# Projection turns at two places of each half, and a prologue that splits from PSUM and fills the first stacks within SBUF

**Profile.** The page is one execution under the profiler, slowest core; times in us unless marked ns, Lnnn a source line. Parts: engine busy times, 40 slices in busy tenths (PEclk is TensorE's granted clock), DMA queues, the critical chain, the costliest instruction groups (busy, mean ns, idle before and its releaser), DMA issues.

```text
span 780.1 us, 12240 instructions
## 1 busy us (share of the span) xinstructions
PE 684.9 (88%) x4431; PEld 192.1 (25%) x4431; DVE 673.4 (86%) x806; ACT 581.9 (75%) x1112; POOL 194.8 (25%) x341
## 2 busy tenths in 40 slices
PE   5489999999999989989899989899899899899751
PEld 3012222322222222223222222223222122222120
DVE  4898898899999888898999888898999789997177
ACT  3017888888888878788888878788788678888820
POOL 2400301101012415251311425251320113231413
PEclk9557999999999999999999999999999999999985
DMA  3760002323041103342051103341051100000300
GB/s 93 199 133 1 15 16 96 96 67 83 17 109 49 29 15 96 96 95 56 15 137 50 41 3 96 96 96 55 16 129 29 29 15 15 15 15 16 113 24 27
DMA packets 40348, 46.64 MB, mean 60 GB/s; under 512 B 8032, under 2 KB 22496, under 8 KB 40288
## 3 DMA queue, kind: packets, MB, share of 16 engines
q1 hardware_dynamic: 40288, 45.86, 21.9%
HBM read 22.32 MB, written 23.53 MB: 59 GB/s over the span
## 4 chain that ended last, share of the span: by engine, by line
PE 46%; DVE 33%; issue 8%; ACT 7%; DMA 4%; POOL 1%; SPq 0%; ACTq 0%; POOLq 0%; DVEq 0%
DVE neg_max L875 27%; PE psum L577 20%; PE psum L561 11%; PE psum L523 10%; ACT probs L827 3%; ACT heads_sb L795 2%; PE psum L594 2%; DVE stats L921 1%; PE psum L613 1%; DVE denom L894 1%; DMA denom<-head_outputs 1%; DVE shift_turned L883 1%; PE psum L602 1%; PE psum L631 1%; DMA denom<-inverse_sums 1%
## 5 line engine op out<-in xcount | busy, mean ns | idle before, releaser
L875 DVE TENSOR_REDUCE neg_max<-psum 128x1 f32<-128x1024 f32 x512 | 604.4, 1216 | 62.2 <-PE psum L523 57.0
L827 ACT ACTIVATE probs<-psum 128x512 f32<-128x512 f32 x1024 | 537.3, 604 | 151.2 <-PE psum L561 147.7
L523 PE MATMUL psum<-k_stack,q_stack 51*128 51x512 bf16 x1024 | 319.7, 395 | 38.9 <-DVE neg_max L875 23.6
L561 PE MATMUL psum<-q_stack,k_stack 53*128 53x512 bf16 x1024 | 274.0, 388 | 12.6 <-ACT probs L827 8.6
L577 PE MATMUL psum<-probs,v_stage 128*32 128x512 f32 x2048 | 274.7, 608 | 5.4 <-ACT heads_sb L795 5.0
L561 PEld LDWEIGHTS psum<-q_stack,k_stack 53*128 53x128 bf16 x1024 | 69.7, 93 | 278.8 <-ACT probs L827 246.9
L523 PEld LDWEIGHTS psum<-k_stack,q_stack 51*128 51x128 bf16 x1024 | 90.6, 95 | 177.2 <-DVE neg_max L875 148.0
L1194 POOL TENSOR_TENSOR shift_parts<-neg_max,zeros 128x16 bf16<-128x16 f32 x32 | 7.0, 220 | 280.1 <-DVE neg_max L875 280.1
L577 PEld LDWEIGHTS psum<-probs,v_stage 128*32 128x32 f32 x2048 | 41.4, 108 | 77.7 <-issue 58.0
L1221 POOL TENSOR_TENSOR v_stage<-v_full,bias_all 128x32 f32<-128x32 f32 x128 | 29.4, 268 | 0.1
L1229 POOL TENSOR_TENSOR x_res<-x_res,bias_all 128x1024 f32<-128x1024 f32 x4 | 9.4, 2362 | 58.2 <-DMA x_res<-in_x 58.2
(11 more groups left out here) (102 smaller groups left out, 280.9 us busy)
## 6 DMA issues: line engine op xcount, KB each, us to landing
head_outputs<-heads_sb SPq DMA_DIRECT2D x32, 256.0 KB, 2.0
q_stack<-query_rows SPq DMA_DIRECT2D x32, 192.0 KB, 4.1
k_stack<-key_rows_scratch SPq DMA_DIRECT2D x32, 192.0 KB, 5.2
query_rows<-q_parts SPq DMA_DIRECT2D x18, 256.0 KB
key_rows_scratch<-k_parts SPq DMA_DIRECT2D x18, 256.0 KB
x_in<-in_x SPq DMA_DIRECT2D x4, 512.0 KB, 4.4
x_res<-in_x SPq DMA_DIRECT2D x4, 512.0 KB, 6.6
numer<-head_outputs SPq DMA_DIRECT2D x3, 512.0 KB, 4.9
```

Of the source, the lines that this page charges most:

```text
L523: mm = nc.tensor.matmul(max_slot(k)[:, kh, :], q_stack[rows, slot, head // 2, q0:q0 + 128], k_stack[rows, slot, head // 2, kh * 512:(kh + ...
L561: nc.tensor.matmul(ring(exp_turn(h, 2 * k + n)), k_stack[rows, slot, head // 2, kt * 128:(kt + 1) * 128], q_stack[rows, slot, head // 2, q ...
L827: nc.scalar.activation(probs[:, k, n, :], ring(exp_turn(h, 2 * k + n)), ACT.Exp)\
L875: nc.vector.tensor_reduce(neg_max[:, h % 2, column:column + 1], max_slot(k), op=ALU.max, axis=AX.XY, negate=True).then_inc(max_taken, 1)
```

**Old kernel.**

- time, median of 3 runs (lowest, highest): 779.48 us (777.86, 780.45)
- the profiled execution: its own time, its span: 782.04 us, 780.1 us
- busy: PE / DVE / ACT / POOL: 684.9 / 673.4 / 581.9 / 194.8 us
- chain that ended last: PE / DVE / issue / ACT / DMA: 46 / 33 / 8 / 7 / 4 %
- granted TensorE clock, mean over the execution: 0.948

**Computes.**

```python
q, k, v = proj(Wq, bq), proj(Wk, bk), proj(Wv, bv)           # x @ W.T + b, 16 heads of 8
scores = einsum('bqhd,bkhd->bhqk', q, k) / sqrt(8) + alibi_bias
attn = softmax(scores)
x1 = layernorm(x + einsum('bhqk,bkhd->bqhd', attn, v) @ Wo.T + bo)
out = layernorm(x1 + fp4(x1) @ fp4(Wf).T + bf)
```

**Change tried.** The two own turns of a half come after k = 8 and after k = 12. Row statistics move from steps 11 to 15 of halves 2 and 6 to steps 0 to 5 of halves 3 and 7; some GpSimd steps change places within a half, `split_shift` going ahead of several of them. The scale of Q goes into the transposed weight. In the prologue the weights are loaded on ScalarE's queue, the high parts are written by ScalarE from PSUM as bf16, VectorE subtracts them from PSUM, and each head's parts are copied from SBUF to SBUF into the first stacks: 28 copies issued by SyncE, 20 by ScalarE. The last splits of the linear weight go to ScalarE and GpSimd, and GpSimd fills `v_stage` with ones first.

```diff
-OWN_TURNS = 2
+OWN_AT = (8, 12)
+OWN_TURNS = len(OWN_AT)
 def exp_turn(h, e):
-    return h * (EXPS + OWN_TURNS) + e + (OWN_TURNS if e >= EXPS // 2 and h < HALVES - 1 else 0)
+    passed = sum(e >= 2 * (k + 1) for k in OWN_AT) if h < HALVES - 1 else 0
+    return h * (EXPS + OWN_TURNS) + e + passed
 def own_turn(h, n):
-    return h * (EXPS + OWN_TURNS) + EXPS // 2 + n
+    return h * (EXPS + OWN_TURNS) + 2 * (OWN_AT[n] + 1) + n
...
# SyncE, prologue
+        def place_part0(queue, own, part):
+            stack, parts = ((q_stack, q_parts), (k_stack, k_parts))[own]
+            for t, term in enumerate(TERMS):
+                if term[own] == part:
+                    for head in range(HPS):
+                        row = head % 2 * TILE + HD * t
+                        queue.dma_start(stack[row:row + HD, 0, head // 2, :], parts[head * HD:(head + 1) * HD, part, :])\
+                             .then_inc(slot0_loaded[own], 16)
-            for n, w in enumerate((Wq, Wk, Wv, Wo)):
-                sp.dma_start(w_in[:, n, :], w).then_inc(w_loaded, 16)
...
-            sp.wait_ge(prep_v, Q_HIGH)
-            save_part0(0, 0, slot0, slot0_saved[0])
...
-            load_stack(0, 0)
+            sp.wait_ge(q_high0, 2)
+            place_part0(sp, 0, 0)
+            sp.wait_ge(prep_v, Q_MID)
+            place_part0(sp, 0, 1)
+            sp.wait_ge(prep_v, Q_LOW)
+            place_part0(sp, 0, 2)
+            sp.wait_ge(prep_v, K_LOW)
+            place_part0(sp, 1, 2)
+            sp.wait_ge(k_high0, 2)
# TensorE
-            pe.wait_ge(stack_loaded[0], 16 * 4)
+            for own in range(2):
+                pe.wait_ge(slot0_loaded[own], SLOT0_LOADS)
...
-                        if k == 7:
-                            for n in range(2):
-                                if not own_work(h, n, first, last):
-                                    continue
+                        if k in OWN_AT:
+                            n = OWN_AT.index(k)
+                            if own_work(h, n, first, last):
# ScalarE, prologue (its batch_row takes k in OWN_AT as TensorE's does)
+            for n, w in enumerate((Wq, Wk, Wv, Wo)):
+                act.dma_start(w_in[:, n, :], w).then_inc(w_loaded, 16)
...
             for n in range(2):
-                copy_q(0, psum[:, 6 + n, :], n)
+                act.wait_ge(q_ready, n + 1)
+                nc.scalar.activation(half(q_parts[:, 0, :], n), psum[:, 6 + n, :], ACT.Identity, bias=bias_cols[:, 2:3])\
+                    .then_inc(q_high0, 1)
...
+            act.wait_ge(k_high0, 2)
+            place_part0(act, 1, 0)
             act.wait_ge(consts_loaded, CONST_LOADS)
...
+            act.wait_ge(prep_v, K_MID)
+            place_part0(act, 1, 1)
             for n in range(2):
                 copy_v(0, psum[:, 4 + n, :], n)
+            act.wait_ge(prep_w, 2)
+            nc.scalar.activation(wfT, psum[:, 7, 0:128], ACT.Identity).then_inc(wf_turned, 1)
# VectorE, prologue
-            chain(nc.vector.tensor_copy(q_parts[:, 0, :], q_full[:, :]))
-            chain(nc.vector.tensor_tensor(rest[:, :], q_full[:, :], q_parts[:, 0, :], ALU.subtract))
-            chain(nc.vector.tensor_copy(q_parts[:, 1, :], rest[:, :]))
...
+            def split0(high, bank, bias, left, parts, rest_at, mid_at, low_at):
+                for n in range(2):
+                    dve.wait_ge(high, n + 1)
+                    cols = slice(n * 512, (n + 1) * 512)
+                    chain(nc.vector.scalar_tensor_tensor(out=left[:, cols], in0=psum[:, bank + n, :], scalar=bias,
+                                                         in1=parts[:, 0, cols], op0=ALU.add, op1=ALU.subtract))
+                chain(nc.vector.tensor_copy(parts[:, 1, :], left[:, :]))
+                chain(nc.vector.tensor_tensor(parts[:, 2, :], left[:, :], parts[:, 1, :], ALU.subtract))
+            split0(q_high0, 6, bias_cols[:, 2:3], rest, q_parts, Q_REST, Q_MID, Q_LOW)
+            split0(k_high0, 2, bias_cols[:, 1:2], denom, k_parts, K_REST, K_MID, K_LOW)
...
# VectorE, round
-                            if h in (2, 6) and 11 <= k <= 14:
+                            if h in (3, 7) and k < 4:
-                            if h in (2, 6) and k == 15:
+                            if h in (3, 7) and k == 4:
-                            if h in (3, 7) and k == 0:
+                            if h in (3, 7) and k == 5:
# GpSimd, prologue: ones first, then
+            pool.wait_ge(prep_v, K_LOW)
             for slot in range(SLOTS):
                 stage_values(0, slot)
+            pool.wait_ge(wf_turned, 1)
+            for n in range(3):
+                nc.gpsimd.tensor_copy(wf_parts[:, n, :], wfT).then_inc(wf_split, 1)
...
```

More of the change, by code:

```diff
@@ L38 @@
 TINY = 1e-30
-Q_HIGH, Q_REST, Q_MID, K_REST, K_MID = range(2, 7)
-PREP_STEPS = 25
+Q_REST, Q_MID, Q_LOW, K_REST, K_MID, K_LOW = 4, 5, 6, 8, 9, 10
+WF_STEPS = 5
 WARM_UP = 10
@@ L106 @@
 EXPS = 2 * PAIRS
-OWN_TURNS = 2
+OWN_AT = (8, 12)
+OWN_TURNS = len(OWN_AT)
 def exp_turn(h, e):
-    return h * (EXPS + OWN_TURNS) + e + (OWN_TURNS if e >= EXPS // 2 and h < HALVES - 1 else 0)
+    passed = sum(e >= 2 * (k + 1) for k in OWN_AT) if h < HALVES - 1 else 0
+    return h * (EXPS + OWN_TURNS) + e + passed
 def own_turn(h, n):
-    return h * (EXPS + OWN_TURNS) + EXPS // 2 + n
+    return h * (EXPS + OWN_TURNS) + 2 * (OWN_AT[n] + 1) + n
 EXP_TURNS = {exp_turn(h, e): (h, e) for h in range(HALVES) for e in range(EXPS)}
+OWN_TURN_AT = {own_turn(h, n): (h, n) for h in range(HALVES - 1) for n in range(OWN_TURNS)}
 ROW_TURNS = HALVES * EXPS + (HALVES - 1) * OWN_TURNS
-assert ROW_TURNS % 3 == 0
+assert ROW_TURNS % 3 == 0 and len(EXP_TURNS) + len(OWN_TURN_AT) == ROW_TURNS
 def own_work(h, n, first, last):
@@ L132, in occupant @@
     while p >= 0 and p not in EXP_TURNS:
-        h, n = divmod(p, EXPS + OWN_TURNS)
-        if own_work(h, n - EXPS // 2, first, last):
+        h, n = OWN_TURN_AT[p]
+        if own_work(h, n, first, last):
             return p
@@ L273, in layer @@
         warm_ready, bias_loaded = sem("warm_ready"), sem("bias_loaded")
-        k_high0, q_low0, k_low0 = sem("k_high0"), sem("q_low0"), sem("k_low0")
-        slot0_saved = [sem(f"slot0_saved_{n}") for n in "qk"]
+        q_high0, k_high0 = sem("q_high0"), sem("k_high0")
+        slot0_loaded = [sem(f"slot0_loaded_{n}") for n in "qk"]
+        wf_turned, wf_split = sem("wf_turned"), sem("wf_split")
         W_LOADS, CONST_LOADS = 16 * 5, 16 * 7
+        SLOT0_LOADS = 16 * len(TERMS) * HPS
+        def place_part0(queue, own, part):
[6 more added lines that the diff above has]
+                             .then_inc(slot0_loaded[own], 16)
         ROW_EXPS = HALVES * EXPS
@@ L316, in load_stack @@
                 for own, (stack, rows, saved) in enumerate(((q_stack, q_rows, q_saved), (k_stack, k_rows, k_saved))):
[L317 to L320, removed]
+                    sp.wait_ge(saved, (nb + 1) * 16 * len(TERMS))
                     for odd in range(2):
@@ L381, in load_heads @@
                     sp.wait_ge(tail_g, g_tail(r - 1, "rounded"))
+                else:
+                    sp.wait_ge(wf_split, WF_STEPS)
                 rows = heads_dram[b, :, :, a * 128:z * 128].rearrange("s (h r) t -> (s h) r t", r=VW)
@@ L428, in _ @@
             sp.dma_start(idf[:, :], ident_f).then_inc(w_loaded, 16)
-            for n, w in enumerate((Wq, Wk, Wv, Wo)):
-                sp.dma_start(w_in[:, n, :], w).then_inc(w_loaded, 16)
             sp.dma_start(bias_cols[:, 0:1], bq.rearrange("(p o) -> p o", o=1)).then_inc(bias_loaded, 16)
             sp.dma_start(bias_cols[:, 1:2], bk.rearrange("(p o) -> p o", o=1)).then_inc(bias_loaded, 16)
+            load_consts(slice(0, 1), consts_first)
             sp.dma_start(wf, Wf).then_inc(consts_loaded, 16)
@@ L438, in _ @@
             sp.dma_start(idb[:, :], ident_b).then_inc(consts_loaded, 16)
-            load_consts(slice(0, 1), consts_first)
-            slot0, others = slice(0, HPS), slice(HPS, HEADS)
-            sp.wait_ge(prep_v, Q_HIGH)
-            save_part0(0, 0, slot0, slot0_saved[0])
-            sp.wait_ge(k_high0, 2)
[L445 to L453, removed]
-            load_stack(0, 0)
+            sp.wait_ge(q_high0, 2)
[6 more added lines that the diff above has]
+            place_part0(sp, 1, 2)
+            sp.wait_ge(k_high0, 2)
+            others = slice(HPS, HEADS)
             for part in range(3):
@@ L539, in wait_bank @@
                 else:
-                    h, n = divmod(p, EXPS + OWN_TURNS)
-                    n -= EXPS // 2
+                    h, n = OWN_TURN_AT[p]
                     if h == 0:
@@ L544, in wait_bank @@
                     if h == 1:
-                        pe.wait_ge(q_copied, 2 * nb + n + 1)
+                        pe.wait_ge(q_copied, 2 * (nb - 1) + n + 1)
                     if h == 2:
@@ L548, in wait_bank @@
                     if h == 3:
-                        pe.wait_ge(k_copied, 2 * nb + n + 1)
```

(81 more changed lines are left out.)

**Estimate beforehand.** The prediction took VectorE's maxima (604.4 us busy, 62.2 us idle before them) to bound the kernel. From 779.5 us it took 18 for the turns and 5.5 for the prologue, giving 756 us, range 744 to 770.

**Effect.** New time over old: 1.013, so slower.

| | before | after |
|---|---|---|
| time, median (lowest, highest), 4 runs each | 779.97 us (777.86, 784.28) | 791.46 us (789.98, 795.27) |
| ratio to before, 95% interval | | 1.013 (1.0101 to 1.0159) |
| the profiled execution: its own time, its span | 782.04, 780.1 us | 795.27, 793.5 us |

The account below looks back on a forecast made before the run.

Parts of the forecast that it names:

- the issue of one copy: Prologue: each small copy issues in about 0.26 us, so 28 on SyncE, from about 11 us, fit before 19 to 20.
- 5.5 us off the prologue: Prologue: copies land near 22 us, where the first score product started at 27.50 us; saves 5.5 us.
- its way to be slower: Prologue and turns: issues at two or three times 0.26 us, 1.16 us VectorE starvation per turn; 784 us, chance slower 0.04.
- bf16 parts of K ready near 18 us: Prologue: reading PSUM directly drops a cast and full copies, so all K parts are ready near 18 us.
- The K subtraction: Prologue, VectorE: the subtraction, 3.02 us beside GpSimd, should come near 1.3 us.
- Turns apart: Rounds: single turns at k = 8 and 12 each leave some 0.5 us of VectorE starvation, not about 1; takes back 18 us.
- no value products ahead of the turn: Rounds: both turns, at k = 8 and 12, follow pairs without value products; no size of its own.
- Moved statistics and GpSimd steps: Rounds: the moved row statistics and GpSimd steps have room; counted as nothing.

**Why the prediction was wrong.**

**The main cause: 48 small copies, sized from the wrong row.** The change fills the first operand stacks by 48 copies of 16 KB within SBUF, where the kernel before saved the parts to HBM and loaded them again. The prediction took 0.26 us for the issue of one copy, from a load of a few constant rows out of HBM, let 28 of them pass SyncE's queue in 8 us, and took 5.5 us off the prologue. This step failed: an issue took 0.70 us (view of one line, duration in ns as least/median/most, in the changed kernel):

```profile
L292 SPq DMA_DIRECT2D q_stack<-q_parts x24: 624/702/792, 14.5 to 31.3; - x24
L292 ACTq DMA_DIRECT2D k_stack<-k_parts x20: 632/717/1282, 16.3 to 30.9; - x20
L292 SPq DMA_DIRECT2D k_stack<-k_parts x4: 624/625/691, 32.0 to 34.1; - x4
```

SyncE was busy with its 28 from 14.5 to 34.7 us, and the first score product waited until 36.2 us, where it had started at 27.5 us. Of these 8.7 us, 3.3 us come from slow work before the copies in this execution (below); with the new prologue alone the copies started at 11.2 us, and the first product came at 32.8 us, 5.3 us late.

With the new prologue alone the kernel was 0.99% slower (0.68 to 1.31%). With the same prologue, but the first stacks filled through HBM as before, it was 0.11% faster (0.35% faster to 0.13% slower). The first product came 7.0 us sooner, the profiled execution was 7.1 us shorter, and the median fell from 788.58 to 781.39 us. So the copies, which cost about 7 us against the way through HBM, are the main cause of the measured slowdown. The rest of the change (turns at steps 8 and 12, moved statistics, GpSimd's new order) without the new prologue was even with before (1.0003). The two parts give 1.0% of the measured 1.3%, whose interval (1.01 to 1.59%) just allows it.

A nearer row stood in the same prologue before, three saves of 64 KB out of SBUF, 0.61 us each; 28 at that price are 17 us:

```profile
14.03 1.83 SPq L308 DMA_DIRECT2D key_rows_scratch<-k_parts  x3
```

The prediction named the mechanism as its way to be slower: issues at two or three times 0.26 us (measured 2.7 times), and 1.16 us of idle VectorE for each turn (measured 1.21). It gave that 4 in 100.

The Trainium skill, "DMA: Bandwidth & Descriptors", section "Issuing engines are not separate DMA queues", says that issuing on several engines saves only the time to initiate a DMA, "which is usually small relative to the DMA itself". For these small copies the time is not small: an issue took 0.62 to 0.79 us on SyncE, 0.3 to 0.4 of the 1.98 us from the start of the last issue to its landing, and 28 in a row held SyncE for 20 us.

**What was right in the prologue, and for what reason.** The prediction had the bf16 parts of K ready near 18 us; they were ready at 20.9 us, and at 17.6 us where the projections were fast. The K subtraction took 1.54 us where it took 3.02 us (1.3 was forecast). That reading PSUM directly did this is not shown. In the kernel before, GpSimd worked at the same time; the subtraction of Q, of the same shape and out of SBUF while GpSimd was idle, took 1.23 us there:

```profile
11.89 1.23 DVE L1057 TENSOR_TENSOR rest<-q_full,q_parts 128x1024 f32<-128x1024 f32 x1
...
13.92 2.12 POOL L1310 TENSOR_TENSOR q_parts<-rest,q_parts 128x1024 bf16<-128x1024 f32 x1 [13.10 <-DVE q_parts L1058]
14.10 3.02 DVE L1060 TENSOR_TENSOR denom<-k_full,k_parts 128x1024 f32<-128x1024 f32 x1 [0.26 <-ACT k_parts L809]
...
15.98 2.66 POOL L1311 MEMSET v_stage<- 128x3072 f32 x1
```

In the changed kernel GpSimd does nothing from 3.4 to 32.9 us. With the stacks filled through HBM the rest of the new prologue brought the first product to 25.8 us, 1.7 us sooner than before; behind the copies it only reached the queue sooner.

**Slow projections in one execution.** In the profile after, the eight projection products took 5.39 us instead of 3.67 us, and the transposes ahead of them 1.11 and 1.92 us instead of 0.73 and 1.04 us. SyncE's copies began 3.3 us later than with the new prologue alone. The granted clock reads 1.00 over both, so no row here says why. An execution in which TensorE had waited longer for the weights (1.18 us against 0.90) had fast products, so lateness alone does not make them slow. This stays open.

**Turns apart: the term was wrong in sign.** A turn is a projection, or another product of a neighbouring sequence, that TensorE does between the score products; the kernel before has two of them back to back after step 7 of the 16 steps of a half (half of the queries of four heads; eight halves make a round, which is one sequence). The prediction let each turn by itself, after step 8 or 12, leave 0.5 us of idle VectorE, since VectorE would hold most of a 1.20 us reduction while TensorE is away, and took back 18 us. This step failed: in a half of the third round, a turn of 1.12 us was followed by 0.69 + 0.52 = 1.21 us of idle VectorE. Between turns neither engine has time to spare; a stretch of 9.6 us without own work in the kernel before (stretch, length, then busy us of TensorE, its weight loads, VectorE, ScalarE and GpSimd, clock, DMA share, GB/s):

```profile
436.00:445.60 9.60, 9.38 (x66) 2.45 (x64) 9.39 (x9) 8.26 (x16) 5.42 (x4) 1.00 0.02 3
```

TensorE's time in a turn therefore came back as idle VectorE at each place that was tried: 1.98 us of projections were followed by 2.05 us as one piece after step 7, by 1.55 + 0.52 us as one piece after step 8, and by twice 0.69 + 0.52 us as two pieces. Over the whole execution VectorE's idle time before the maxima was 61.6 us with the change but for its prologue and 62.2 us before, so almost nothing of the 18 us was taken back.

The turns at 8 and 12 cost about 6 us: the change without its prologue took 1.0003 of the time before, the same with both turns left after step 7 took 0.9926. With both turns together after step 8 the ratio was 0.999, so most of this cost lies in the place that the prediction counted as an advantage (no value products ahead of the turn). The trace shows TensorE waiting 0.25 us for ScalarE ahead of a turn after an even step, and none after step 7. That the value products of an odd step give ScalarE the time to free the turn's bank is my reading of it; no run isolated it.

**Moved statistics and GpSimd steps: counted as nothing, worth 0.74%.** In the last of the four rounds of the kernel before, GpSimd multiplied the heads by inverse sums, waiting 23.19 us for a transfer, ahead of the small shift operations whose result VectorE transposes next, and VectorE idled 3.21 us. With the shift first this is gone: the kernel before with the moved statistics and GpSimd's new order alone took 775.83 us against 782.0 (0.53 to 0.94% faster). The two were not run apart, and with the old order the wait differs between executions (1.07 to 3.41 us in four profiles). In the whole change the gain only pays for the turns.

**What to carry to other kernels.**

Price each DMA by its issue on the queue, from a row with the same source and of like shape, and multiply by the count before replacing a few large transfers by many small ones; a shorter path does not help while the queue issues. Before splitting a burst, look at the busy time of the engine that does it in an undisturbed stretch: here it had no time to spare (9.38 of 9.60 us), and the split gained nothing. On an in-order engine, put what others wait for ahead of work that itself waits for a transfer.

**What the runs showed of the hardware that was not expected.**

An issue of a 16 KB copy within SBUF took 0.70 us at the median on SyncE and 0.72 us on ScalarE, as much as a 64 KB save to HBM (0.65 us) and more than twice the 0.26 us of a load of constant rows. SyncE's last four, with ScalarE's issues over, took 0.625 us. ScalarE computed nothing while it issued: its table function came at 25.62 us, after 9.40 us of issuing. In the kernel before, VectorE's subtraction of 128x1024 values took 1.23 us with GpSimd idle and 3.02 us while GpSimd subtracted and filled a tile, and the cast behind them 0.69 and 2.03 us; no run isolated this. The same eight products took 3.67 or 5.39 us in different executions with a granted clock of 1.00 in both rows.
